# Attention in 32 steps: moving decoding, late sums and low halves between VectorE, GpSimd and ScalarE

**Profiler page.** How to read it: one execution, slowest core, us unless ns; L and a number is a source line. 1 busy time by engine, 2 the same in 40 slices (tenths; PEclk the granted TensorE clock), 3 DMA queues, 4 the chain that set the end, 5 groups by cost and what they waited for, 6 DMA issues and landing times.

```text
span 281.5 us, 6128 instructions; the slowest of 8 cores (276.0 to 281.5 us)
## 1 busy us (share of the span) xinstructions
PE 252.0 (90%) x2332; PEld 182.7 (65%) x2332; DVE 207.4 (74%) x436; ACT 163.4 (58%) x360; POOL 123.3 (44%) x122
## 2 busy tenths in 40 slices
PE   5699999995999989999999989879799895999991
PEld 3598789864666657666664557546565683678870
DVE  2769841656579989889869656999799877687754
ACT  5547697528511375243107576688888626787763
POOL 1052823861740019112203367587456403596760
PEclk9979999998899999999999798999999999799999
DMA  6999679587486663234671872434553100000001
GB/s 153 331 324 292 195 171 249 171 228 178 146 263 159 228 190 97 101 144 135 155 253 51 237 272 55 135 82 97 117 136 95 36 0 3 0 0 3 0 1 75
DMA packets 29295, 39.10 MB, mean 139 GB/s; under 512 B 2897, under 2 KB 18129, under 8 KB 29266
## 3 DMA queue, kind: packets, MB, share of 16 engines
q1 hardware_dynamic: 25136, 31.34, 38.3%
q10 hardware_dynamic: 4130, 7.37, 9.2%
HBM read 33.46 MB, written 5.24 MB: 138 GB/s over the span
## 4 chain that ended last, share of the span: by engine, by line
PE 46%; DVE 17%; ACT 11%; POOL 9%; DMA 8%; issue 7%; SPq 1%; POOLq 0%; ACTq 0%; DVEq 0%
PE bank L1277 16%; PE bank L1394 7%; DMA q_parts<-parts 5%; POOL gsum L578 5%; PE bank L1260 5%; PE banks_mx L1298 4%; ACT prob L774 4%; DVE banks_mx L965 2%; DMA xs<-in_x 2%; PE banks_tp L1218 2%; POOL w_lo_v L534 2%; DVE packed_sb L993 2%; PE banks_mx L1420 2%; DVE packed_sb L996 2%; DVE banks_tp L965 2%
## 5 line engine op out<-in xcount | busy, mean ns | idle before, releaser
L481 POOL TENSOR_TENSOR w_gu_sb<-packed_sb,unit 128x704 f16<-128x704 f16 x16 | 22.5, 1405 | 46.0 <-DVE packed_sb L996 46.0
L672 ACT COPY v<-bank 128x512 f32<-128x512 f32 x16 | 9.4, 588 | 34.3 <-PE bank L1277 34.3
L774 ACT ACTIVATE prob<-bank 128x496 f32<-128x496 f32 (+7 forms) x64 | 22.0, 401 | 11.9 <-PE bank L1370 11.7
L664 ACT ACTIVATE parts<-bank,bias_col 128x512 f16<-128x512 f32 (+1 forms) x20 | 12.9, 643 | 24.8 <-PE bank L1260 21.8
L520 POOL TENSOR_TENSOR ha_lo<-ht,ha_hi 128x512 fp32r<-128x512 f32 x10 | 12.8, 1287 | 31.8 <-ACT ha_hi L655 31.5
L951 DVE SCALAR_TENSOR_TENSOR parts<-bank,bias_col,parts 128x512 f16<-128x512 f32 (+1 forms) x20 | 13.8, 690 | 17.1 <-ACT parts L664 16.9
L1166 DVE SCALAR_TENSOR_TENSOR gu<-bank,sc,gu 128x256 f32<-128x256 f32 x44 | 19.8, 481 | 8.2 <-ACT gu L813 7.9
L970 DVE TENSOR_REDUCE max_part<-banks_mx 128x2 f32<-128x1024 f32 x14 | 17.1, 1223 | 10.4 <-PE banks_mx L1298 10.4
L1447 PE MATMUL bank<-h_hi,w_gu_sb 128*128 128x256 f16 x88 | 21.7, 287 | 2.8 <-POOL h_lo L569 1.3
L1394 PE MATMUL bank<-prob,v 128*32 128x256 f32 (+15 forms) x512 | 22.8, 296 | 1.0 <-DVE prob L1089 1.0
L813 ACT ACTIVATE gu<-bank,sc 128x256 f32<-128x256 f32 x44 | 19.2, 471 | 7.9 <-PE bank L1449 7.9
(11 more groups left out here) (180 smaller groups left out, 698.1 us busy)
## 6 DMA issues: line engine op xcount, KB each, us to landing
k_st<-k_parts SPq DMA_DIRECT2D x48, 128.0 KB, 3.2
packed_sb<-in_packed_gu SPq DMA_DIRECT2D x16, 352.0 KB, 4.5
k_parts<-parts SPq DMA_DIRECT2D x16, 256.0 KB, 4.1
mod_late<-in_wmod ACTq DMA_DIRECT2D x4, 1024.0 KB, 8.8
xs<-in_x ACTq DMA_DIRECT2D x3, 1024.0 KB, 10.8
packed_sb<-in_packed_dn SPq DMA_DIRECT2D x11, 256.0 KB, 3.2
w_stage<-in_w_qkv SPq DMA_DIRECT2D x2, 1024.0 KB, 13.9
mod_first<-in_wmod SPq DMA_DIRECT2D x3, 512.0 KB, 8.9
```

What stands on the lines that cost most here:

```text
L481: nc.gpsimd.tensor_tensor(w_gu[:, k, p * PW:(p + 1) * PW], values_of(n, PW), unit14[:, :].to_broadcast([P, PW]), ALU.mult).then_inc(decode ...
L774: nc.scalar.activation(prob[:, u % SLOTS, j, 0:seen(m)], sc_ps[i % SB_BANKS][:, 0:seen(m)], ACT.Exp, scale=HD ** -0.5).then_inc(prob_ready, 1)
```

**Old kernel.**

| | before |
|---|---|
| median of 3 runs | 283.04 us (281.89 to 284.72) |
| profiled execution: own time; span of its slowest core | 283.26 us; 281.5 us |
| busy over the span: PE, DVE, ACT, POOL | 252.0, 207.4, 163.4, 123.3 us |
| 120 to 140 us (chunk 4): PE, DVE, ACT, POOL | 20.00, 18.22, 6.13, 5.44 us |
| 160 to 180 us (attention) | 18.05, 12.93, 13.38, 10.88 us |
| 180 to 200 us (attention) | 17.66, 19.57, 16.42, 15.40 us |
| 200 to 215 us (attention) | 12.51, 12.94, 13.85, 8.37 us |

**Computes.**

```python
mod = (_silu(L0_c) @ L0_wmod).reshape(1, 6, 1, -1)
sa, ca, ga, sb, cb, gb = (mod[:, i] for i in range(6))
ga = (2 * (ga >= 0) - 1) * jnp.maximum(jnp.abs(ga), 0.25)          # gb alike
h = _layernorm(x) * (1 + ca) + sa                                  # x: [1, 2048, 512]
x = x + ga * attn(h, w_qkv, b_qkv, w_out, b_out)                   # causal, 16 heads of 32
h = _layernorm(x) * (1 + cb) + sb
x = x + gb * ffn(h)

# ffn: weights are 4-bit codes (0, .5, 1, 1.5, 2, 3, 4, 6 and their negatives), eight to an int32,
# with a float16 scale for each output and 128 inputs
gate_up = einsum('bsh,oh->bso', h, dequant(gate_up_packed, gate_up_scales))    # 512 -> 2 * 1408
y = einsum('bsi,hi->bsh', silu(gate) * up, dequant(down_packed, down_scales))  # 1408 -> 512
ffn = y / sqrt(mean(y * y) + 1e-6)
```

**Patch.** Gate/up codes are masked as 16-bit words by VectorE straight into the weights; the factor 2^14 goes into the scales, and GpSimd no longer unpacks them. The late sums are a product on GpSimd and a copy with accumulation on ScalarE. The low halves of the down weights are subtracted by GpSimd. Nine pieces are decoded in chunk 4 instead of six. The units of maxima are spread over the steps a little differently, four of them moving from chunk 4 to chunk 3, and in the attention steps VectorE takes the late unit of a step in that step, after the decoding, instead of at the start of the next one. Five of the first loads of pieces are issued in other places.

```diff
     UNITS_AT = {(2, 3): 4, (2, 4): 2, (2, 5): 2, (2, 6): 4, (2, 7): 4,
-                (3, 0): 4, (3, 1): 4, (3, 2): 4, (3, 3): 2, (3, 4): 2, (3, 5): 2, (3, 6): 2, (3, 7): 4,
-                (4, 0): 4, (4, 1): 4, (4, 2): 4, (4, 3): 4, (4, 4): 4, (4, 5): 4}
+                (3, 0): 4, (3, 1): 4, (3, 2): 4, (3, 3): 4, (3, 4): 2, (3, 5): 2, (3, 6): 4, (3, 7): 4,
+                (4, 0): 4, (4, 1): 4, (4, 2): 4, (4, 3): 4, (4, 4): 4}
-    DECODED_EARLY = (0, 1, 1, 1, 1, 0, 1, 1)
-    DECODED = [(1, 0, 1, 0, 1, 0, 1, 0), (2, 0, 1, 0, 2, 0, 1, 1), (0, 1, 0, 1, 0, 1, 1, 1), (0, 1, 0, 1, 0, 1, 1, 1)]
+    DECODED_EARLY = (0, 1, 1, 1, 1, 2, 2, 1)
+    DECODED = [(0, 0, 1, 0, 1, 0, 1, 0), (1, 0, 1, 0, 1, 0, 1, 1), (0, 1, 0, 1, 1, 0, 1, 1), (0, 1, 0, 1, 1, 1, 1, 0)]
-    LATE_AT = {(2, 0): 0, (2, KT): 1, (3, 3): 2, (3, KT + 1): 3}
+    LATE_SUMMED_AT = {(2, 2): 0, (3, 0): 1, (3, 2): 2, (3, KT + 2): 3}
+    LATE_MODS_AT = {(2, KT): 0, (3, 2): 1, (3, KT): 2, (3, KT + 3): 3}
...
# SyncE
                     if n:
                         unstack(e, n - 1)
+                    if e == NE - 1 and n:
+                        load_piece(RING + n - 1)
-            for n in range(RING, NEARLY + RING):
+            for n in range(RING + KT - 1, NEARLY + RING):
                 load_piece(n)
...
# GpSimd
-            def unpack(n):
-                pool.wait_ge(masked, n + 1)
-                k, p = n // GU_PIECES, n % GU_PIECES
-                nc.gpsimd.tensor_tensor(w_gu[:, k, p * PW:(p + 1) * PW], values_of(n, PW),
-                                        unit14[:, :].to_broadcast([P, PW]), ALU.mult).then_inc(decoded, 1)
+            def low_down(d):
+
+                pool.wait_ge(down_hi_done, d + 1)
+                nc.gpsimd.tensor_tensor(w_dn[:, d, 1, :], down_val[:, d % 2, :], w_dn[:, d, 0, :].bitcast(F32), ALU.subtract)\
+                  .then_inc(down_lo_done, 1)
+            def scale_late(n):
+                pool.wait_ge(late_loaded[n % 2], 16 * (n // 2 + 1))
+                for f in range(KT):
+                    nc.gpsimd.tensor_tensor(mod_late[n % 2][:, f, :], mod_late[n % 2][:, f, :], c_keep[:, :], ALU.mult)\
+                      .then_inc(late_scaled, 1)
...
                 if e == 2:
                     for h in range(2 * KT):
                         constant_row(h)
-
-            pool.wait_ge(v_ready, ST - TC)
-            for n in range(NEARLY):
-                unpack(n)
-            pool.wait_ge(v_ready, ST)
+                    pool.wait_ge(silu_ready, 2)
+                    scale_late(0)
+                if e == 3:
+                    scale_late(1)
+                    scale_late(2)
+                if e == 4:
+                    scale_late(3)
+
             for u in range(len(STEPS)):
+                for n in PIECES_AT[u - 2] if u >= 2 else ():
+                    if n >= NGU:
+                        low_down(n - NGU)
                 for n in PIECES_AT[u]:
-                    if n < NGU:
-                        unpack(n)
-                    else:
+                    if n >= NGU:
                         scale_down(n - NGU)
...
+            for u in (-2, -1):
+                for n in PIECES_AT[u]:
+                    low_down(n - NGU)
...
# ScalarE
+            def sum_late(n, fs):
+
+                for f in fs:
+                    act.wait_ge(late_scaled, n * KT + f + 1)
+                    nc.scalar.activation(mod_late[n % 2][:, f, :], mod_late[n % 2][:, f, :], ACT.Copy,
+                                         accum_out=mods[:, MODS_LATE[n], f:f + 1]).then_inc(late_summed, 1)
...
-                    if (e, n) == (3, 0):
+                    if (e, n) in LATE_SUMMED_AT:
+                        sum_late(LATE_SUMMED_AT[e, n], range(KT // 2))
+                    if (e, n - 1) in LATE_SUMMED_AT:
+                        sum_late(LATE_SUMMED_AT[e, n - 1], range(KT // 2, KT))
+                    if (e, n) == (3, 2):
                         load_late(3)
...
# VectorE
                 nc.vector.tensor_scalar(words, words, shift[:, :], 3, ALU.logical_shift_left, ALU.arith_shift_right)\
                   .then_inc(shifted, 1)
                 dve.wait_ge(shifted, n + 1)
-                nc.vector.tensor_scalar(words, words, 0x8E000000 - 2 ** 32, None, ALU.bitwise_and).then_inc(masked, 1)
+                if n < NGU:
+
+                    k, p = n // GU_PIECES, n % GU_PIECES
+                    if n in (0, NEARLY):
+                        dve.wait_ge(v_ready, ST if n else ST - TC)
+                    nc.vector.tensor_scalar(w_gu[:, k, p * PW:(p + 1) * PW].bitcast(I16),
+                                            words.bitcast(I16).rearrange("p (w h) -> p w h", h=2)[:, :, 1], 0x8E00 - 2 ** 16, None,
+                                            ALU.bitwise_and).then_inc(decoded, 1)
+                else:
+                    nc.vector.tensor_scalar(words, words, 0x8E000000 - 2 ** 32, None, ALU.bitwise_and).then_inc(masked, 1)
...
-                    if (e, s) in LATE_AT:
-                        others += [(late_sum, LATE_AT[e, s], f) for f in range(KT // 2)]
-                    if (e, s - 1) in LATE_AT:
-                        n = LATE_AT[e, s - 1]
-                        others += [(late_sum, n, f) for f in range(KT // 2, KT)] + [(late_modulation, n)]
+                    if (e, s) in LATE_MODS_AT:
+                        others += [(late_modulation, LATE_MODS_AT[e, s])]
...
             for u, (g, m) in enumerate(STEPS):
                 place = u % PAIRS_K
-                if u:
-                    maxima(late_unit(u - 1))
-                else:
+                if u == 0:
...
                 for n in PIECES_AT[u]:
                     decode(n)
-                if u >= 2:
-                    for n in PIECES_AT[u - 2]:
-                        if n >= NGU:
-                            low_down(n - NGU)
                 if place == LAG + 2 and g:
                     low_y(g - 1)
                 if u == PAIRS_K:
-                    nc.vector.tensor_copy(sc[:, :], sc16[:, :]).then_inc(sc_done, 1)
+                    nc.vector.tensor_scalar(sc[:, :], sc16[:, :], F16_SHIFT, None, ALU.mult).then_inc(sc_done, 1)
...
+                maxima(late_unit(u))
                 cut(u)
...
-            for u in (-2, -1):
-                for n in PIECES_AT[u]:
-                    low_down(n - NGU)
```

More of the change, by code:

```diff
@@ L45 @@
 F32, F32R = mybir.dt.float32, mybir.dt.float32r
-F16, I32 = mybir.dt.float16, mybir.dt.int32
+F16, I32, I16 = mybir.dt.float16, mybir.dt.int32, mybir.dt.int16
 ALU = mybir.AluOpType
@@ L228, in adaln_rows @@
         shift = small("shift", [P, 1], I32)
-        unit14 = small("unit14", [P, 1], F16)
         sc16 = small("sc16", [P, GU // P * KT], F16)
@@ L268, in adaln_rows @@
         silu_ready, mod_step, mods_ready = sem("silu_ready"), sem("mod_step"), sem("mods_ready")
-        late_used = sem("late_used")
+        late_scaled, late_summed = sem("late_scaled"), sem("late_summed")
         gate_spread, gate_rows_ready, gates_placed = sem("gate_spread"), sem("gate_rows_ready"), sem("gates_placed")
@@ L465, in _ @@
             nc.gpsimd.memset(eps[:, 1:2], RMS_EPS).then_inc(consts, 1)
-            nc.gpsimd.memset(unit14[:, :], F16_SHIFT).then_inc(consts, 1)
             for t in (ident, ident16):
@@ L476, in values_of @@
                 return packed[:, n % RING, 0:words].bitcast(F16).rearrange("p (w h) -> p w h", h=2)[:, :, 1]
-            def unpack(n):
-                pool.wait_ge(masked, n + 1)
-                k, p = n // GU_PIECES, n % GU_PIECES
-                nc.gpsimd.tensor_tensor(w_gu[:, k, p * PW:(p + 1) * PW], values_of(n, PW),
-                                        unit14[:, :].to_broadcast([P, PW]), ALU.mult).then_inc(decoded, 1)
             def scale_down(d):
-                pool.wait_ge(masked, NGU + d + 1)
+                pool.wait_ge(masked, d + 1)
                 pool.wait_ge(scale_loaded[d % 2], 16 * (d // 2 + 1))
@@ L611, in load_late @@
                 if n > 1:
-                    act.wait_ge(late_used, n - 1)
+                    act.wait_ge(late_summed, (n - 1) * KT)
                 act.dma_start(mod_late[n % 2][:, :, :], io["wmod"][MODS_LATE[n]].rearrange("f p k -> p f k"))\
                    .then_inc(late_loaded[n % 2], 16)
+            def sum_late(n, fs):
[3 more added lines that the diff above has]
+                                         accum_out=mods[:, MODS_LATE[n], f:f + 1]).then_inc(late_summed, 1)
             def deviation(e):
@@ L670, in copy_values @@
                 if t == ST - TC:
-                    act.wait_ge(late_used, len(MODS_LATE))
+                    act.wait_ge(late_summed, len(MODS_LATE) * KT)
                 nc.scalar.copy(v[:, t, :], v_ps[t % 2][:, :]).then_inc(v_evac, 1)
@@ L741, in _ @@
                     copy_values(e, n)
+                    if (e, KT + n) in LATE_SUMMED_AT:
+                        sum_late(LATE_SUMMED_AT[e, KT + n], range(KT // 2))
```

(5 more changed lines are left out.)

**Effect.** The edit cost 2.0% of the run time.

The changed kernel takes 289.34 us (287.76 to 290.81) against 282.5 us (281.89 to 284.72) before: a ratio of 1.0199, 95% interval 1.0142 to 1.0256. It is slower, by about 2%. Its profiled execution took 289.69 us and the span of its slowest core is 287.9 us.

A forecast was written before the change was run, and what follows sets the result against it. The prediction took VectorE to set the attention's pace, with GpSimd the next limit after the change. Its terms were 283.0 - 4.4 - 0.8 + 1.4 = 279.2 us, range 276.0 to 282.8 us.

The forecast's parts named there:

- The late sums were called off the path: Up to the projections' end: TensorE is nearly always busy, so taking these sums from VectorE wins no time.
- VectorE would no longer set the pace of the attention: Attention stage: VectorE loses nine low halves, 7.1 us, and three pieces of gate/up decoding, about 4.2 us.
- half of TensorE's 8.7 us of waits would be won: Attention stage: TensorE's waits for score banks (6.1 and 1.6 us) and VectorE's cut (1.0 us) shrink, winning 4.4 us.
- GpSimd would become the next limit: Last sixteen attention steps: ten down pieces at about 2.7 us each fill 27 us of about 32 on GpSimd.
- the other side: Last sixteen steps: GpSimd falls behind, ScalarE waits, score banks free later; about 287 us; slower by over 1%: chance 0.12.
- One more piece before the first row maxima: End of chunk 4: one more piece decoded before the maxima TensorE waits on, 1.4 us lost.
- Two low halves ahead of the feed-forward layer: Behind the second norm, before VectorE's first gate/up sums: 1.6 us of low halves leave, half counted, 0.8 us won.

**Why the prediction was wrong.**

- **The late sums were called off the path, since TensorE is nearly always busy up to the end of the projections. This step failed, and it is the main cause of the measured slowdown.** Freeing VectorE there wins nothing that shows, as the prediction said; but the change put a new wait into VectorE's order of work. At the last projection step of chunk 3 VectorE stood 5.4 us before the last gate (the one made out of the fourth late row), whose sums ScalarE could finish only behind the copy of the step's values; the maxima queued behind it kept TensorE's score banks, TensorE stood for 2.5 us and then ran for some 4 us mostly at the lower clock (granted 0.57), in all about 4.5 us. With that one wait moved behind the maxima, and nothing else altered, the kernel took 284.99 us instead of 289.34 us (ratio to before 1.0068 instead of 1.0199), about 3.8 us by the ratios. The prediction looked at how busy the engines are and not at which instruction now stands ahead of the maxima.
- **VectorE would no longer set the pace of the attention, and half of TensorE's 8.7 us of waits would be won, 4.4 us. This step failed too, even in its sign:** the attention grew from 70.10 to 72.75 us. The 7.1 us of low halves left VectorE, but its shifts and masks of the down pieces grew by 9.5 us (811 and 427 ns to 1139 and 962 ns), since they stand still while GpSimd subtracts or scales: in 35 us of the last attention steps VectorE was busy for 32.3 us before and still for 30.9 us after. With the low halves put back on VectorE alone the kernel took 286.34 us and the attention 69.40 us; with the low halves moved to GpSimd in the kernel before, and nothing else, the attention grew from 70.10 to 74.90 us. The Trainium skill, "SBUF — State Buffer", section "Who interferes with whom", states that VectorE and GpSimd share a pair of ports as an exclusive lock that an instruction holds to its end, and that a `tensor_scalar` can take it in its two-port modes. The trace agrees: a mask that meets a subtraction takes 1.38 us and ends just after it, one that meets no instruction of GpSimd 0.43 us.
- **GpSimd would become the next limit, at about 2.7 us for each down piece, with ScalarE waiting for it.** The wait came as named: ScalarE's waits for scaled pieces went from 5.1 to 6.4 us, the longest from 1.3 to 2.3 us, and subtraction and scaling took 1.38 and 1.18 us. But GpSimd was not the only limit: in 35 us of the last attention steps it was busy for 28.8 us and waited for VectorE's masks for most of the rest, masks that it had in part held up itself. The prediction took GpSimd as a cap on the gain and as a loss only on the other side, where it priced this alone at 287 us. That this lies near the measured 289.3 us is luck: it puts 5.8 us on GpSimd's subtractions, where the attention grew by 2.65 us, and has nothing for the late gate.
- **One more piece before the first row maxima would cost 1.4 us.** It was over-sized: the stretch from the gates' product to the first exponential went from 11.6 to 11.8 us, 0.2 us.
- **Two low halves ahead of the feed-forward layer, of whose 1.6 us half would be won, 0.8 us.** It was under-sized: the stretch behind the attention became 2.2 us shorter, since those subtractions held up GpSimd's own low half (1.99 us, now 0.78 us), for which TensorE waited 1.34 us, and on six of the eight cores TensorE's clock fell behind that wait.

The terms as they came out, by the medians of the stretches: +4.75 (late gate), +0.2, +2.65 (attention), -2.2, in all +5.4 us; the slowest core, which sets the time, lost 6.4 us. With the late gate and the low halves both put back, the ratio to the kernel before is 0.9992 (0.9952 to 1.0031): these two account for the loss, within that interval.

**What to carry to other kernels.**

When work moves from one engine to others, look for the result that the first engine still needs, and at the place in its queue where it now waits: here a wait ahead of maxima that TensorE's banks depend on cost 4.8 us, and the sums taken off VectorE won nothing that shows. Work moved from VectorE to GpSimd is not off VectorE when the two meet in time (7.1 us moved, 9.5 us came back on its shifts and masks); count the instructions of VectorE that will start during the moved one, not the busy time alone. A step that waits for a late sum may go behind work that doesn't need it: here one entry of a table moved it, and gave back 3.8 us.

**What the runs showed of the hardware.**

A wait of 2.5 us on TensorE cost 1.6 us more behind it: for about 4 us the granted clock was 0.57 on average and a product of 512 columns took 0.63 us instead of 0.39 us. Behind a shorter wait it fell too, but not always: at the feed-forward layer of the kernel before, TensorE waited 1.34 us on all eight cores (on core 2 it was busy for 1.42 of the 4 us before the next products), and the clock fell on six of them.

The 16-bit mask with a strided source (704 of every other word, 0.53 us alone) is held up by GpSimd like the 32-bit one: it took 1.53 us where GpSimd was at work on the gated output weights. Over all cores, 121 of them met no instruction of GpSimd and took 0.53 us, seven met one and took 1.47 to 1.53 us. The other way round, GpSimd's low half of a 128x256 block took 0.78, 1.38 and 1.99 us beside none, one and two subtractions of VectorE.

```profile
166.13 1.53 DVE L1023 TENSOR_SCALAR w_gu_sb<-packed_sb 128x704 int16<-128x704 int16 x1
```

What the attention loses to the held-up shifts and masks alone, and what to the longer row of work in GpSimd's own queue, was not separated by a run.
